# Embedding lookups of 512 samples a pair ahead, and a new order of loads, in a DLRM tower

**Profile.** One profiled execution on the slowest core, in us unless ns is written; L12 is line 12 of the kernel. 1 busy time (PEld: TensorE's weight loads), 2 busy tenths in 40 slices (PEclk: granted clock), 3 DMA queues, 4 the chain that ended last, 5 costly groups with the idle time before them and its releaser, 6 DMA issues.

```text
span 365.1 us, 9935 instructions
## 1 busy us (share of the span) xinstructions
PE 347.9 (95%) x4090; PEld 323.7 (89%) x4090; DVE 247.2 (68%) x245; ACT 185.7 (51%) x383; POOL 256.5 (70%) x278
## 2 busy tenths in 40 slices
PE   6977788999999999999999999999999999999997
PEld 5876788998899988998899988998899988998886
DVE  6999978939589294956669294956669294963130
ACT  2898547355534545444644545444643545444553
POOL 5777777777777777777777777777777777777020
PEclk9999999999999999999999999999999999999999
DMA  6992733342142312432233411432133311312110
GB/s 189 371 337 77 252 102 91 89 124 59 52 121 59 126 52 61 123 101 75 59 92 85 128 53 50 125 94 83 50 92 87 122 56 52 108 53 59 41 25 2
DMA packets 21222, 36.28 MB, mean 99 GB/s; under 512 B 6712, under 2 KB 13322, under 8 KB 21194
## 3 DMA queue, kind: packets, MB, share of 16 engines
q0 software_dynamic: 8704, 17.62, 16.9%
q1 hardware_dynamic: 12490, 18.26, 15.9%
HBM read 32.71 MB, written 0.01 MB: 90 GB/s over the span
## 4 chain that ended last, share of the span: by engine, by line
PE 83%; DVE 9%; DMA 3%; issue 2%; ACT 1%; SPq 1%; DVEq 0%
PE x_bank L640 35%; PE g_bank L682 15%; PE x_bank L713 11%; PE t_bank L656 8%; PE x_bank L728 7%; DVE onehot L433 6%; PE x_bank L701 4%; DMA table_raw<-tbl 3%; DVE table_lo L421 3%; PE g_bank L640 1%; PE t_bank L728 1%; PE x_bank L734 1%; DVE blocks L447 1%; PE g_bank L713 1%; SPq L274 0%
## 5 line engine op out<-in xcount | busy, mean ns | idle before, releaser
L393 POOL DMA_INDIRECT rows<-tbl,index x268 | 253.7, 947 | 83.0 <-issue 78.9
L433 DVE TENSOR_TENSOR onehot<-ids,row_number 128x2048 fp32r<-128x2048 int16 (+1 forms) x74 | 178.7, 2469 | 18.8 <-PE x_bank L640 16.9
L640 PE MATMUL x_bank<-onehot,table_hi 128*128 128x256 f32 x624 | 154.9, 289 | 8.3 <-issue 4.4
L640 PE MATMUL x_bank<-onehot,table_lo 128*128 128x256 f32 x624 | 151.3, 283 | 0.0
L640 PEld LDWEIGHTS x_bank<-onehot,table_hi 128*128 128x128 f32 x624 | 119.4, 191 | 13.0 <-issue 12.1
L640 PEld LDWEIGHTS x_bank<-onehot,table_lo 128*128 128x128 f32 x624 | 119.7, 192 | 0.0
L565 ACT ACTIVATE features<-x_bank 128x256 f32<-128x256 f32 x72 | 45.7, 635 | 84.9 <-PE x_bank L640 84.0
L447 DVE COPY blocks<-g_bank 26x208 f32<-26x208 f32 x128 | 46.6, 364 | 56.2 <-PE g_bank L682 52.0
L682 PEld LDWEIGHTS g_bank<-features 128*58 128x58 f32 x2048 | 57.6, 133 | 9.3 <-issue 4.3
L682 PE MATMUL g_bank<-features 128*58 128x52 f32 x2048 | 61.3, 217 | 2.6 <-ACT features L517 1.5
L529 ACT ACTIVATE blocks<-g_bank 26x208 f32<-26x208 f32 x128 | 43.2, 338 | 24.1 <-PE g_bank L682 22.1
(11 more groups left out here) (45 smaller groups left out, 125.5 us busy)
## 6 DMA issues: line engine op xcount, KB each, us to landing
rows<-tbl,index POOLq DMA_INDIRECT x268, 2.5
table_raw<-tbl SPq DMA_DIRECT2D x6, 512.0 KB, 12.6
table_raw<-tbl SPq DMA_DIRECT2D x4, 640.0 KB, 12.7
ids<-ids_onehot SPq DMA_DIRECT2D x8, 256.0 KB, 3.8
ids<-ids_onehot SPq DMA_DIRECT2D x8, 192.0 KB, 3.4
ids<-ids_onehot SPq DMA_DIRECT2D x8, 128.0 KB, 3.3
dense_feature<-dense_t SPq DMA_DIRECT2D x8, 128.0 KB
dense<-dense_t SPq DMA_DIRECT2D x8, 128.0 KB, 2.5
```

The costliest lines, as they stand in the source:

```text
L393: pool.indirect_dma_start(out=rows[u][:, n, :], out_offset=None, in_=tables[GATHER_FIELDS[n]], in_offset=bass.IndirectOffsetOnAxis(ap=inde ...
L433: dve.tensor_tensor(onehot[k % ONEHOT_SLOTS][0:KROWS, :, :], ids[0:KROWS, PAIR * k:PAIR * (k + 1)].unsqueeze(1).broadcast_to([KROWS, KTS[k ...
L640: last_mm = pe.matmul(lookup_bank(k)[:, 0:PAIR], table[0:KROWS, kt, :], onehot[k % ONEHOT_SLOTS][0:KROWS, kt, :], start=kt + part == 0, st ...
```

**Starting point.**

| | busy, share of the span | instructions |
|---|---|---|
| TensorE matmul | 347.9 us, 95% | 4090 |
| TensorE weight load | 323.7 us, 89% | 4090 |
| VectorE | 247.2 us, 68% | 245 |
| ScalarE | 185.7 us, 51% | 383 |
| GpSimd | 256.5 us, 70% | 278, of which 268 gathers |

**Reference program.**

```python
combined = jnp.concatenate([dense_output[:, None, :], embeddings], axis=1)   # [2048, 27, 128]
interactions = jnp.einsum('bfd,bgd->bfg', combined, combined)
iu, ju = jnp.triu_indices(27, k=1)
z = jnp.concatenate([dense_output, interactions[:, iu, ju]], axis=1)
h = jnp.concatenate([z, r_dense_output], axis=1)
h = jnp.maximum(h @ W_top1 + b_top1, 0.0)     # 607 -> 512
h = jnp.maximum(h @ W_top2 + b_top2, 0.0)     # 512 -> 256
y = h @ W_top3                                # 256 -> 1
```

**Modification.** From the second pair on, most lookups take the same table for two pairs at once (512 columns). The features of even pairs lie in slots 0 to 26 and those of odd pairs in slots 5 to 31 of 32, so that five tables of the next odd pair, or four and the extra one of the next even pair, go into slots that the pair at hand leaves free. `LOOKUPS` lists by phase which table is looked up for which pairs. A one-hot is made in chunks that fit a slot of 10, 8 or 8 blocks of 256 columns (5, 4 or 4 of 512). The extra field is looked up for pairs 3 and 4 instead of 1 and 2. The ids have five places of 512; SyncE loads weights before the ids that wait for one-hots. Loops over pairs are unrolled.

```diff
-EXTRA_PAIRS = (1, 2)
+EXTRA_PAIRS = (3, 4)
-ID_PARTS = ((0, 1), (1, 3), (3, 6), (6, 10))
+SLOT_BLOCKS = KTS[0:ONEHOT_SLOTS]
+EVEN_FIRST, ODD_FIRST = (4, 5, 6, 7, 8), (0, 1, 2, 3)
+SHIFT = 5
+LOOKUPS = (
+    [(k, (0,)) for k in range(K1H)],
+    [(k, (1,)) for k in EVEN_FIRST] + [(k, (2, 1)) for k in ODD_FIRST],
+    [(k, (2, 3)) for k in EVEN_FIRST],
+    [(k, (4, 3)) for k in ODD_FIRST] + [(K1H, (4, 3))],
+    [(k, (4, 5)) for k in EVEN_FIRST],
+    [(k, (6, 5)) for k in ODD_FIRST],
+    [(k, (6, 7)) for k in EVEN_FIRST],
+    [(k, (7,)) for k in ODD_FIRST],
+)
+def plan_chunks():
+    chunks = []
+    for s, made in enumerate(LOOKUPS):
+        for i, (k, pairs) in enumerate(made):
+            begin = 0
+            while begin < KTS[k]:
+                room = [SLOT_BLOCKS[(len(chunks) + n) % ONEHOT_SLOTS] // len(pairs) for n in range(ONEHOT_SLOTS)]
+                left = KTS[k] - begin
+                count = next(n for n in range(1, 2 * ONEHOT_SLOTS) if sum((room * 2)[:n]) >= left)
+                size = min(room[0], -(-left // count))
+                chunks.append((s, i, begin, begin + size))
+                begin += size
+    return chunks
+ID_PLACES = 5
+EARLY_LOADS = 2
+ID_COLS = 2 * PAIR
...
+            def load_ids(n):
+                if n >= ID_PLACES:
+                    s, _, end = ID_LOADS[n - ID_PLACES]
+                    sp.wait_ge(onehot_made, chunks_of(s, end - 1)[-1] + 1)
...
-            for part in range(2):
-                sp.wait_ge(onehot_made, ID_PARTS[part][1])
-                load_ids(1, part)
             load_table(K1H)
-            for part in range(2, len(ids_loaded)):
-                sp.wait_ge(onehot_made, min(ID_PARTS[part][1], K1H))
-                load_ids(1, part)
+            load_ids_of(1, slice(0, EARLY_LOADS))
             sp.wait_ge(dense_placed, 1)
             load_dense_feature(1)
             sp.dma_start(w1z[0:ZROWS, :, :], w_pairs).then_inc(w1z_loaded, 16)
...
             sp.dma_start(b2s[:, :], b2).then_inc(tail_weights_loaded, 16)
+            load_ids_of(1, slice(EARLY_LOADS, ID_PLACES))
...
-            def make_onehot(s, k, first):
+            def make_onehot(c):
+                s, i, begin, end = CHUNKS[c]
+                k, pairs = LOOKUPS[s][i]
+                width, blocks_made = PAIR * len(pairs), end - begin
+                load, col, end_col = ids_at(s, i)
+                dve.wait_ge(ids_loaded[load % ID_PLACES], 16 * (load // ID_PLACES + 1))
+                if c >= ONEHOT_SLOTS:
+                    dve.wait_ge(chunk_multiplied, c - ONEHOT_SLOTS + 1)
                 dve.tensor_tensor(
+                    onehot[c % ONEHOT_SLOTS][0:KROWS, 0:blocks_made * width].rearrange("p (t c) -> p t c", c=width),
+                    ids[0:KROWS, col:end_col].unsqueeze(1).broadcast_to([KROWS, blocks_made, width]),
+                    numbers(KTS[k])[:, begin:end].unsqueeze(2).broadcast_to([KROWS, blocks_made, width]),
                     ALU.is_equal).then_inc(onehot_made, 1)
...
                 copy_blocks(s, 0, first)
+                for c in coming[begin:end]:
+                    make_onehot(c)
                 if not first:
                     multiply_outputs(s - 1)
                 copy_blocks(s, 1, first)
-                    for k in range(end, lookups(s + 1)):
-                        make_onehot(s + 1, k, False)
-                        if first and k == 5:
-                            split_table(K1H)
+                for c in coming[end:]:
+                    make_onehot(c)
                 if first:
+                    split_table(K1H)
...
+                for c in chunks_of(s, i):
+                    _, _, begin, end = CHUNKS[c]
+                    pe.wait_ge(onehot_made, c + 1)
+                    for kt in range(begin, end):
+                        for part, table in enumerate((table_hi[k], table_lo[k])):
+                            last_mm = pe.matmul(sums, table[0:KROWS, kt, :], onehot_block(c, kt),
+                                                start=kt + part == 0, stop=kt + part == KTS[k])
+                    last_mm.then_inc(chunk_multiplied, 1)
```

More of the change, by code:

```diff
@@ L51 @@
 ONEHOT_SLOTS = 3
-ID_PARTS = ((0, 1), (1, 3), (3, 6), (6, 10))
+SLOT_BLOCKS = KTS[0:ONEHOT_SLOTS]
+EVEN_FIRST, ODD_FIRST = (4, 5, 6, 7, 8), (0, 1, 2, 3)
+SHIFT = 5
+EXTRA_AT = len(ODD_FIRST)
+DENSE_AT = EXTRA_AT + 1
+GATHERED_AT = DENSE_AT + 1
+EVEN_FIRST_AT = GATHERED_AT + NGATHER - 1
+TABLE_AT = {k: n for n, k in enumerate(ODD_FIRST)} | {k: EVEN_FIRST_AT + n for n, k in enumerate(EVEN_FIRST)} | {
+    K1H: EXTRA_AT}
 EARLY = 2
@@ L82, in is_extra @@
 def is_extra(s):
-    return s in EXTRA_PAIRS if isinstance(s, int) else False
+    return s in EXTRA_PAIRS
 def extras_before(s):
-    return sum(p < s for p in EXTRA_PAIRS) if isinstance(s, int) else len(EXTRA_PAIRS)
+    return sum(p < s for p in EXTRA_PAIRS)
+LOOKUPS = (
[8 more added lines that the diff above has]
+)
@@ L90, in lookups @@
 def lookups(s):
-    return K1H + is_extra(s)
+    return len(LOOKUPS[s])
 def lookups_before(s):
-    return K1H * s + extras_before(s)
+    return sum(lookups(p) for p in range(s))
+def plan_chunks():
[11 more added lines that the diff above has]
+    return chunks
@@ new lines, with chunks_of, chunks_of_pair, plan_ids @@
+CHUNKS = plan_chunks()
+def chunks_of(s, i):
+    return [c for c, chunk in enumerate(CHUNKS) if chunk[0:2] == (s, i)]
+def chunks_of_pair(s):
+    return [c for c, chunk in enumerate(CHUNKS) if chunk[0] == s]
+def plan_ids():
+    loads = [(0, 0, 1)]
+    for s, made in enumerate(LOOKUPS):
+        i = 1 if s == 0 else 0
+        while i < len(made):
+            both = i + 1 < len(made) and len(made[i][1]) + len(made[i + 1][1]) == 2
+            loads.append((s, i, i + 1 + both))
+            i += 1 + both
+    return loads
@@ new lines, with load_width, ids_at, groups_after @@
+ID_LOADS = plan_ids()
+ID_PLACES = 5
+EARLY_LOADS = 2
+ID_COLS = 2 * PAIR
+def load_width(n):
+    s, begin, end = ID_LOADS[n]
+    return sum(PAIR * len(LOOKUPS[s][i][1]) for i in range(begin, end))
+def ids_at(s, i):
+    n = next(n for n, (of, begin, end) in enumerate(ID_LOADS) if of == s and begin <= i < end)
+    begin = ID_COLS * (n % ID_PLACES) + PAIR * (i - ID_LOADS[n][1])
+    return n, begin, begin + PAIR * len(LOOKUPS[s][i][1])
+def groups_after(s, i):
+    late = groups(s) - lookups(s)
+    return range(max(i + late, 0) if i else 0, max(i + late + 1, 0))
@@ L98, in groups, with first_slot @@
+def first_slot(s):
+    return SHIFT * (s % 2)
 def groups(s):
@@ L133, in build @@
         table_hi = [sbuf(f"table_hi{k}", [128, KTS[k], D], f32r) for k in range(NTABLES)]
-        onehot = [sbuf(f"onehot{i}", [128, KTS[i], PAIR], f32r) for i in range(ONEHOT_SLOTS)]
-        ids = sbuf("ids", [128, NTABLES * PAIR], i16)
+        onehot = [sbuf(f"onehot{i}", [128, SLOT_BLOCKS[i] * PAIR], f32r) for i in range(ONEHOT_SLOTS)]
+        ids = sbuf("ids", [128, ID_PLACES * ID_COLS], i16)
         row_idx = sbuf("row_idx", [128, sum(KT_OF)], i32)
@@ L193, in staged_hi, with lookup_sums, in_gram_bank, onehot_block @@
             return t_bank[bank_of[n] - 2][0:KROWS, 0:kt, :]
-        def lookup_bank(k):
-            return x_bank[k % 2] if k < K1H else g_bank[0]
+        def lookup_sums(s, i):
+            if (s, i) == (1, EARLY):
+                return t_bank[TBANKS - 1][:, 0:PAIR // TILE, :].rearrange("d f p -> d (f p)")
+            bank = g_bank[0] if in_gram_bank(s, i) else x_bank[i % 2]
+            return bank[:, 0:PAIR * len(LOOKUPS[s][i][1])]
+        def in_gram_bank(s, i):
+            return i == lookups(s) - 1 and lookups(s) % 2 == 0
+        def onehot_block(c, kt):
+            s, i, begin, end = CHUNKS[c]
+            width = PAIR * len(LOOKUPS[s][i][1])
+            return onehot[c % ONEHOT_SLOTS][0:KROWS, width * (kt - begin):width * (kt - begin + 1)]
         def transpose_banks(s, u):
-            return TBANKS - 1 if isinstance(s, int) and s == 0 and u == 0 else TBANKS
+            return TBANKS - 1 if s == 0 and u == 0 else TBANKS
         def numbers(kt):
@@ L206, in build @@
         gathered = [[sem(f"gathered{u}_{g}") for g in range(NGRP)] for u in range(2)]
-        ids_loaded = [sem(f"ids_loaded{i}") for i in range(len(ID_PARTS))]
+        ids_loaded = [sem(f"ids_loaded{i}") for i in range(ID_PLACES)]
         row_idx_made = sem("row_idx_made")
@@ L223, in build @@
         onehot_made = sem("onehot_made")
-        lookup_done = sem("lookup_done")
+        chunk_multiplied = sem("chunk_multiplied")
         lookup_copied = sem("lookup_copied")
@@ L244, in build @@
         block = ctx.enter_context(nc.Block())
[L246 to L252, removed]
         def bank_blocks(u, i, j):
@@ L271, in _, with load_ids_of @@
         def _(sp):
[L272 to L283, removed]
+            def load_ids(n):
+                if n >= ID_PLACES:
+                    s, _, end = ID_LOADS[n - ID_PLACES]
```

(166 more changed lines are left out.)

**Effect.** The kernel now needs 0.75% less time.

The kernel took 363.6 us in the median of six runs (363.19 to 366.07), against 366.69 us before: a ratio of 0.9925 (95% interval 0.990 to 0.995), 3.1 us less.

What follows compares the result with a forecast made beforehand. TensorE was taken to set the pace; about 12 us less work there, mostly taken back by VectorE, summed to about -4 us, with GpSimd's gathers a floor near the same place: 363.5 us, range 361.3 to 368.5.

Steps and rivals of the forecast that it cites:

- The cost of a wide matmul: TensorE lookups: 512 columns at about 0.215 us against 0.24 us for two of 256; 488 such, about 12 us less work.
- VectorE's share: One-hots for the lookups: halved slots need more instructions, so VectorE takes back most of TensorE's about 12 us.
- The sum by pairs: Lookup phases: pair 1 +7 us less about 1, pairs 2 to 6 -1.7 to +2.8, pair 7 -10; together about -4 us.
- The floor of the gathers: GpSimd's gathers, one every 1.25 us without a gap, let the last tile come forward only about 4 us.
- The way to a slower kernel: VectorE's waits in pairs 1 and 3 cost some 7 us more, eating pair 7's gain: about 370 us; slower 0.22.
- VectorE's price: One-hot compares on VectorE: 1.05 ns for a column of a block and 0.12 us for an instruction.

**Why the prediction was right on the time, and wrong on its terms.**

The prediction was 363.5 us, faster, with a range of 361.3 to 368.5 us; the kernel took 363.6 us. The main cause is the width of the lookup matmuls, 512 columns instead of 256: with the same plan and one-hots, but the wide matmuls issued in halves of 256 columns, the kernel took 365.53 us, and 1.3 us of the gain are left. The width saves TensorE about 6 us, and the waits for VectorE's one-hots take 3.2 us of it back: with half the columns compared and 42 gathers left out it took 360.2 us, against 363.44 us with the gathers left out alone. By the trace of that run those 1.3 us lie ahead of pair 1's lookups, where pair 0's grams end 1.8 us earlier than before.

- **The cost of a wide matmul was mis-sized.** The prediction took 0.215 us from a layer-1 record, against 0.24 us for two narrow lookups of 256 columns, and made of it 12 us less TensorE work. The wide lookups follow each other every 0.227 us. Two narrow ones take 0.238 to 0.24 us, so 488 wide ones save about 6 us. A record of another kind of matmul was used as if the columns alone set the cost.

- **VectorE's share was mis-sized the other way.** "VectorE takes most of it back" stood for some 8 of 12 us; it was 3.2 of about 6. With half the columns compared, pair 3's lookup phase (from its first lookup to the layers behind it) went from 24.1 to 22.9 us only, and pair 1's from 27.4 to 25.9, while before they were 20.7 and 20.7. Most of what those phases gained in length is therefore TensorE's own work, moved there from pair 7 by the new plan, and not waiting.

- **The sum by pairs held, partly by luck.** Forecast for the phases of pairs 2 to 6 were -1.7, +2.8, +0.6, -2.4 and +0.6 us; the traces give -1.8, +3.5, +0.6, -2.2 and +0.8. For pair 7 -10 us was forecast and -10.1 measured. The forecast followed VectorE's chunks, and TensorE needs nearly as long for the same phases: with half the columns compared they still took 21.2, 22.9, 21.0, 18.4 and 21.2 us, against 21.4, 24.1, 21.3, 18.4 and 21.4. Such a sum is right on the time and says little of which engine to relieve. Its working does not come out either: at the prediction's own prices, the chunks behind the first give about +3.4, +1.0 and +1.0 us for pairs 3, 4 and 6, and the sum would be -2.6 instead of -4 us.

- **The stretch ahead of pair 1 had no term.** For pair 1 about +6 us was forecast. Its phase grew by 6.7 us, but started 1.8 us earlier in the trace, so that the layers behind it start at 83.3 instead of 78.5 us, +4.9. Part of that is a wait of 0.56 us for VectorE that fell away because VectorE now makes one one-hot of pair 1 less ahead of its copies of pair 0's gram sums; the timelines show it, no run tests it.

- **The floor of the gathers was there, but not reached.** The prediction put it about 4 us below the time before. With half the columns compared the kernel stopped at 362.76 us, 4.2 us below, with the last chain made of gathers; leaving gathers out of the changed kernel alone gave 363.44 us, no gain. It would hold a faster kernel: with both taken away the time fell another 2.6 us.

- **The way to a slower kernel**, 7 us more waiting for VectorE in pairs 1 and 3, did not come about: half the columns compared shortened those phases by only 1.6 and 1.2 us.

- **VectorE's price was right.** The prediction's 1.05 ns for a column of a block and 0.12 us for an instruction, read from 2048 and 2560 columns, give 1.73 us for 1536 columns, a size that the kernel before did not have; the changed kernel's chunks of that size took 1746 ns. The Trainium skill, in "VectorE: DVE Perf Modes", section "The TRN2 errata", gives (N + 151)/0.96 ns for an fp32 tensor_tensor add, which is 2291 ns at 2048; the compares of 16-bit ids here took 2282 ns at 2048 columns, within half a per cent of it.

Not settled: the kernel with the wide matmuls in halves is still 1.3 us faster than before. Its lookup phases take 147.4 us in all, against 147.3 us before, so the difference lies ahead of them, where pair 0's grams end at 55.92 instead of 57.72 us. That end differs by 0.7 us between executions of kernels that are alike up to there, and no run takes apart what moved it. Nor do the runs show an effect of the order of loads: the old order took 363.98 us (363.39 to 365.18).

**What to carry to other kernels.**

Before a matmul is widened, the price of the width should come from matmuls of the same kind at two widths, by the distance of their starts in a stretch without waits; another kind of matmul in the same kernel can have another price (here 0.215 against 0.227 us). Where two engines need nearly the same time for a phase, a forecast from one of them can be right on the time while its reasons are wrong, and only taking each suspect's work away shows whose time it is. A producer that works ahead through a few slots can take back part of what a faster consumer saves (here 3.2 of 6 us), and the next limit (here the gathers, 1 us below) should be looked up before more is put into that producer.

**What was not expected of the hardware.**

A lookup matmul seems to have a fixed part: starts 0.227 us apart at 512 columns and 0.119 to 0.12 us at 256 give, on a straight line through the two (an estimate), about 0.107 us for 256 columns and 0.012 us for the instruction. Layer-1 records, six for three matmuls of 256 columns, follow each other every 1.29/6 = 0.215 us. That each of them passes its 256 columns twice, as the prediction took it, no run shows, and what makes the lookups dearer was not tried.

The Trainium skill, in "TensorE: Matmul & The Clock Gate", section "Back-to-back issue gap", gives N/2.4 + 2.5 ns for the isolated gap of a single matmul at full clock, 216 ns at 512 columns; the lookups of 512 columns, 227 ns apart, do not agree with it. The same section gives about 131 ns for 512 columns in a stream of weight loads and matmuls; the lookups here, each with new weights, are 227 ns apart, and the measurement decides.

One of the executions traced had the clock fall. The windows of the first trace of the changed kernel (us, length, TensorE busy and count, granted clock, share of the DMA engines, GB/s):

```profile
45.00:50.00 5.00, 3.15 (x53) 1.00 0.46 128
50.00:55.00 5.00, 5.00 (x31) 0.66 0.30 84
55.00:60.00 5.00, 4.98 (x139) 1.00 0.21 57
```

Between 50 and 55 us the granted clock is 0.66, a mean over the levels of 1.2 and 2.4 GHz. In the five microseconds ahead of it TensorE was busy for 3.15 us and idle for 1.85 us. The same lookup in that execution and in the second, from the chains of waits:

```profile
49.37 2.48 PE x_bank L724 x16
```

```profile
47.80 1.92 PE x_bank L724 x16
```

That execution took 366.07 us, where the second, with the clock at 1.0 throughout, took 362.86 us. Not all of the difference is the clock: up to the end of pair 0's grams (59.08 against 55.96 us) slower instructions cost about 1.6 us, and 1.4 us are the idle stretch ahead of them, 1.85 instead of 0.48 us.
